# A graph attention pass whose one-hots come from broadcast rows and whose sums get one bank per group

**Trace summary.** The page is one execution under the profiler, slowest core; times in us unless marked ns, Lnnn a source line. Parts: engine busy times, 40 slices in busy tenths (PEclk is TensorE's granted clock), DMA queues, the critical chain, the costliest instruction groups (busy, mean ns, idle before and its releaser), DMA issues. The chain is left out here.

```text
span 12103.0 us, 181510 instructions
## 1 busy us (share of the span) xinstructions
PE 7578.9 (63%) x40572; PEld 6139.0 (51%) x40573; DVE 7713.2 (64%) x20269; ACT 2271.6 (19%) x5837; POOL 6693.9 (55%) x6504
## 2 busy tenths in 40 slices
PE   4888880046666628989100004999957777777498
PEld 4677760046666514445100004999946666666344
DVE  8999991058888881020899996556566666666601
ACT  0111110012222100000100000111135555555100
POOL 0777777777777743000377776555427666666100
PEclk9555555555555559989555556778778888888699
DMA  1000000046666657768366664555623333333277
GB/s 32 2 2 2 2 2 2 20 129 198 198 199 198 192 161 251 270 228 293 113 203 204 204 205 140 145 145 151 139 73 101 99 99 98 100 98 100 22 278 254
DMA packets 1067852, 1618.22 MB, mean 134 GB/s; under 512 B 254180, under 2 KB 808128, under 8 KB 1029024
## 3 DMA queue, kind: packets, MB, share of 16 engines
q1 hardware_dynamic: 498336, 978.40, 24.4%
q0 software_dynamic: 234960, 339.86, 11.1%
q10 hardware_dynamic: 334128, 295.97, 8.2%
HBM read 1208.60 MB, written 404.85 MB: 133 GB/s over the span
## 5 line engine op out<-in xcount | busy, mean ns | idle before, releaser
L1305 POOL DMA_INDIRECT big<-tab_h,idx x1664 | 1870.2, 1124 | 2122.1 <-DMA tab_h<-asrc 1190.6
L2088 POOL DMA_INDIRECT big<-tab_kv,idx x1664 | 1583.9, 952 | 956.0 <-issue 461.9
L888 POOL DMA_INDIRECT by_dst<-x,h x1456 | 1589.0, 1091 | 453.3 <-issue 443.7
L888 POOL DMA_INDIRECT by_src<-big,h x1568 | 1506.5, 961 | 492.7 <-issue 477.8
L1390 DVE SCALAR_TENSOR_TENSOR acc<-big,room,acc 128x1280 f32<-128x1280 f32 (+1 forms) x960 | 1378.8, 1511 | 20.1 <-DMA big<-cells 20.1
L1184 DVE SCALAR_TENSOR_TENSOR acc<-acc,h,banks 128x128 f32<-128x128 f32 x3966 | 1084.8, 341 | 254.7 <-DMA cells<-acc 252.9
L1611 PE MATMUL banks<-big,h 128*128 128x448 f32 x2744 | 1037.4, 541 | 16.8 <-DMA big<-cells 16.8
L1642 DVE COPY acc<-banks 128x448 f32<-128x448 f32 x18 | 11.2, 624 | 1567.3 <-PE banks L1611 1565.8
L1374 PE MATMUL banks<-ident,acc 128*128 128x128 f32 x196 | 34.5, 359 | 1416.0 <-DVE acc L1390 1415.6
L1075 PE MATMUL banks<-we2t,idx 128*128 128x8 f32 x3328 | 758.6, 357 | 104.8 <-ACT big L1115 103.7
L1075 PEld LDWEIGHTS banks<-we2t,idx 128*128 128x128 f32 x3328 | 754.5, 332 | 129.5 <-ACT idx L1110 129.1
(11 more groups left out here) (459 smaller groups left out, 14518.6 us busy)
## 6 DMA issues: line engine op xcount, KB each, us to landing
big<-cells SPq DMA_DIRECT2D x262, 1568.0 KB, 6.4
cells<-acc SPq DMA_DIRECT2D x1985, 64.0 KB, 1.5
cells<-acc ACTq DMA_DIRECT2D x1984, 64.0 KB
big<-cells ACTq DMA_DIRECT2D x196, 640.0 KB, 4.1
head_rows<-big SPq DMA_DIRECT2D x416, 264.0 KB, 4.0
big<-head_rows SPq DMA_DIRECT2D x208, 528.0 KB, 3.9
acc<-w_rows SPq DMA_DIRECT2D x208, 512.0 KB
room<-cells SPq DMA_DIRECT2D x32, 1568.0 KB
```

The source lines that it names most:

```text
L888: pool.indirect_dma_start(self.target, bass.IndirectOffsetOnAxis(self.slots[:, t:t + 1], axis=0), self.rec[:, t, :], None).then_inc(self.s ...
L1305: pool.indirect_dma_start(k.stage[:, m % BODY, :], None, k.tab_h_dram, bass.IndirectOffsetOnAxis(k.idx[:, m:m + 1], axis=0)).then_inc(k.ga ...
L2088: pool.indirect_dma_start(far[:, m % (G * RING), 0:2 * C], None, k.tab_kv_dram, bass.IndirectOffsetOnAxis(k.idx[:, m:m + 1], axis=0)).then ...
```

**Old kernel.**

| what | value |
|---|---|
| median of 3 runs | 12122.32 us (12076.02 to 12154.74) |
| the profiled execution: time, span | 12104.78 us, 12103.0 us |
| the weighted pass in it | about 7436 to 8812 us, 1376 us, 6.6 us for a batch |
| DVE, float one-hots of a batch (L1554), in the pass | 204 seen, 1228 ns each |
| DVE, messages of a batch (L1560) | 207 seen, 1220 ns each |
| DVE, the four small operations of a batch (L1534, L1539, L1543, L1548) | 180 to 196 ns each |
| ACT, copy of the turned one-hots (L1481) | 205 seen, 1024 ns each |
| 8200 to 8500 us: PE, DVE, POOL busy | 294.46, 180.95, 162.15 us of 300 |
| the same stretch: granted PE clock, DMA share, GB/s | 0.80, 0.53, 149 |
| 9000 to 9400 us (a later phase): PE busy, granted clock | 288.44 us of 400, 0.84 |

**Computes.**

```python
h = (x @ W).reshape(N, H, C)                        # H = 4 heads, C = 32
src = jnp.concatenate([edge_index[0], loops])
dst = jnp.concatenate([edge_index[1], loops])
a_src = jnp.einsum('nhc,hc->nh', h, att_src)
a_dst = jnp.einsum('nhc,hc->nh', h, att_dst)
e = jax.nn.leaky_relu(a_src[src] + a_dst[dst], 0.2)
m = jax.ops.segment_max(e, dst, num_segments=N)
e = jnp.exp(e - m[dst])
s = jax.ops.segment_sum(e, dst, num_segments=N)
alpha = e / (s[dst] + 1e-16)
out = jax.ops.segment_sum(h[src] * alpha[:, :, None], dst, num_segments=N)
```

**Change tried.** Three things change. First, both forms of the one-hots are made by DVE, in bfloat16, from destination numbers (0 to 127 or the padding, all exact in it). The turned form (node by edge) is compared from rows of destination numbers that a transfer spreads to all 128 partitions; the straight form is compared in a layout of pairs, and ACT turns it back to the float layout that the sums' multiplication reads. PE's turning and its PSUM banks go. The table of values per node is split in three bfloat16 pieces, so that the lookup runs in bfloat16 on 24 columns instead of float on 8, and DVE adds the three pieces. Second, DVE's order in a turn: one-hots and messages come ahead of the additions. Third, the four groups of a batch have four banks. The rows of destination numbers are made once, in the maximum phase, by 13 PE transposes in groups of at most four, ACT copies and one store.

```diff
+    k.loc_rows_dram = nc.dram_tensor("loc_rows", (T, P), BF16, kind="Internal").ap()
...
+            turns = [(lo, min(4, T // P - lo)) for lo in range(0, T // P, 4)]
...
+                if m == STRIPS:
+                    for u, (lo, count) in enumerate(turns):
+                        act.wait_ge(flipped, u + 1)
+                        act.activation(k.loc_tile[:, lo * P:(lo + count) * P], k.psum[u][:, 0:count * P], ACT.Copy)\
+                            .then_inc(rowed, 1)
+                    act.wait_ge(rowed, len(turns))
+                    act.dma_start(k.loc_rows_dram.rearrange("(m t) p -> t m p", t=P),
+                                  k.loc_tile.rearrange("t (m p) -> t m p", p=P)).then_inc(rows_kept, 16)
...
         @block.sync
         def _(sp):
+            def place(b):
+                if b >= BATCH:
+                    sp.wait_ge(crossed, b - BATCH + 1)
+                sp.dma_start(places[b % BATCH], k.loc_rows_dram[b * WIDTH:(b + 1) * WIDTH, :]
+                             .rearrange("t p -> (t p)").partition_broadcast(P)).then_inc(placed[b % BATCH], 16)
...
+                if b + 3 < BATCHES:
+                    place(b + 3)
...
         @block.scalar
...
-                    act.wait_ge(turned, b + 1)
-                    wait(act, looked, b - 1)
-                    act.activation(hot_t[r % 2], tb[r % 2], ACT.Copy).then_inc(copied, 1)
+                    act.wait_ge(marked, b + 1)
+                    wait(act, matched, (b - BATCH + 1) * BATCH)
+                    act.activation(k.hots[:, slots(r), :].rearrange("p (o i) c -> p o i c", i=2),
+                                   mark[r % 2].rearrange("p (o c i) -> p o i c", c=P, i=2), ACT.Copy)\
+                        .then_inc(hot, 1)
...
         @block.tensor
...
-                            ins = pe.matmul(agg[u % 2][:, 0:A1], k.hots[:, m, :], k.rows[:, m, :],
+                            ins = pe.matmul(agg[u][:, 0:A1], k.hots[:, m, :], k.rows[:, m, :],
...
-                if has(0):
-                    b = i * BATCH + r
-                    pe.wait_ge(hot, b + 1)
-                    wait(pe, copied, b - 1)
-                    for t in range(WIDTH):
-                        ins = pe.transpose(tb[r % 2][:, t * P:(t + 1) * P], k.hots[:, slots(r).start + t, :], k.ident[:, :])
-                    ins.then_inc(turned, 1)
...
         @block.vector
...
-                        dve.wait_ge(added, g + 2)
+                        dve.wait_ge(added, g + 4)
...
+                if has(0):
+                    b = i * BATCH + r
+                    wait(dve, looked, b - 1)
+                    dve.wait_ge(placed[r], i * 16 + 16)
+                    dve.tensor_scalar(hot_t[r % 2], places[r], k.row[:, 0:1], None, ALU.is_equal).then_inc(crossed, 1)
+                    wait(dve, hot, b - 1)
+                    hots = mark[r % 2].rearrange("p (o c i) -> p o c i", c=P, i=2)
+                    pair = k.loc_pair[:, bass.ds(b * WIDTH, WIDTH)].rearrange("p (o i) -> p o i", i=2)
+                    ramp = k.ramp_pair[:, :, :].unsqueeze(1).to_broadcast([P, WIDTH // 2, P, 2])
+                    dve.tensor_tensor(hots, ramp, pair.unsqueeze(2).to_broadcast([P, WIDTH // 2, P, 2]), ALU.is_equal)\
+                        .then_inc(marked, 1)
+                if has(3):
+                    b = i * BATCH + (r - 3)
+                    dve.wait_ge(weighed, b + 1)
+                    rows = k.rows[:, slots(r - 3), 0:C].rearrange("p t (h c) -> p t h c", h=H1)
+                    wts = k.rows[:, slots(r - 3), C:A1].unsqueeze(3).to_broadcast([P, WIDTH, H1, D1])
+                    dve.tensor_tensor(rows, rows, wts, ALU.mult).then_inc(ready, 1)
                 add(0)
                 if has(2):
                     b = i * BATCH + (r - 2)
+                    pieces = vb[r % 2][:, 0:WIDTH * look].rearrange("p (t f q) -> p t f q", f=2 * H1, q=3)
                     dve.wait_ge(looked, b + 1)
+                    wait(dve, lowered, b)
+                    dve.tensor_reduce(values, pieces, AX.X, ALU.add).then_inc(valued, 1)
...
-                if has(0):
-                    b = i * BATCH + r
-                    wait(dve, matched, (b - BATCH + 1) * BATCH)
-                    ramp = k.ramp[:, :].unsqueeze(1).to_broadcast([P, WIDTH, P])
-                    mine = k.loc[:, bass.ds(b * WIDTH, WIDTH)].unsqueeze(2).to_broadcast([P, WIDTH, P])
-                    dve.tensor_tensor(k.hots[:, slots(r), :], ramp, mine, ALU.is_equal).then_inc(hot, 1)
```

More of the change, by code:

```diff
@@ L210, in allocate @@
     k.top_scale = k.wk[:, 512:512 + H1]
+    half = WIDTH * P // 2
+    at = BATCH * WIDTH * (A1 + P)
+    spots = [at + r * half for r in range(3)] + [STRIPS * MAX_STRIP + BODY * A1]
+    k.places = [k.big[:, spot:spot + half].bitcast(BF16) for spot in spots]
+    at = 2 * WIDTH * P + NB * 12 + 5 * WIDTH * H1
+    k.loc_pair = room[:, at:at + T // 2].bitcast(BF16)
+    k.loc_tile = room[:, 0:T // 2].bitcast(BF16)
+    at = 2 * WIDTH * P
+    k.near = room[:, at:at + NB * 12].bitcast(BF16).rearrange("p (b f q) -> p b f q", f=2 * H1, q=3)
     k.rows = k.big[:, 0:BATCH * WIDTH * A1].rearrange("p (m c) -> p m c", c=A1)
@@ L1293, in _ @@
             dve.memset(k.loc[:, T:T + G], PAD)
+            if which == "dst":
+                dve.tensor_copy(k.loc_pair, rec[:, :, 1])
 def gather_quad(k, pool, kept, z, first):
@@ L1324, in maximum_phase @@
     kept = [k.sem(f"{n}kept{q}") for q in range(QUARTERS)]
-    tabled, taken, turned, reduced = (k.sem(n + s) for s in ("tabled", "taken", "turned", "reduced"))
+    tabled, taken, turned, reduced, flipped, rowed, rows_kept = (k.sem(n + s) for s in (
+        "tabled", "taken", "turned", "reduced", "flipped", "rowed", "rows_kept"))
     link = Link(k.sem(n + "step"))
@@ L1363, in _ @@
                     act.wait_ge(taken, (m - STRIPS + 1) * H1)
+                if m == STRIPS:
[6 more added lines that the diff above has]
+                                  k.loc_tile.rearrange("t (m p) -> t m p", p=P)).then_inc(rows_kept, 16)
                 load(m)
+            act.wait_ge(rows_kept, 16)
         @block.tensor
         def _(pe):
+            for u, (lo, count) in enumerate(turns):
+                for m in range(lo, lo + count):
+                    ins = pe.transpose(k.psum[u][:, (m - lo) * P:(m - lo + 1) * P], k.loc[:, m * P:(m + 1) * P],
+                                       k.ident[:, :])
+                ins.then_inc(flipped, 1)
+            pe.wait_ge(rowed, len(turns))
             for q, (c, h, b, width) in enumerate(folds):
@@ L1406, in weighted_phase @@
 def weighted_phase(nc, k):
-    hot, turned, copied, looked, summed, leaned, lowered, scored, weighed, ready, matched, added = (
-        k.sem("gat_" + n) for n in ("hot", "turned", "copied", "looked", "summed", "leaned", "lowered", "scored",
-                                    "weighed", "ready", "matched", "added"))
+    marked, hot, crossed, looked, valued, summed, leaned, lowered, scored, weighed, ready, matched, added = (
+        k.sem("gat_" + n) for n in ("marked", "hot", "crossed", "looked", "valued", "summed", "leaned", "lowered",
+                                    "scored", "weighed", "ready", "matched", "added"))
+    placed = [k.sem(f"gat_placed{r}") for r in range(BATCH)]
     loaded = [k.sem(f"gat_loaded{r}") for r in range(BATCH)]
@@ L1414, in weighted_phase @@
     blocks = k.block_of["dst"]
-    near = k.nodev[:, :, :].rearrange("p b c -> p (b c)")
-    hot_t = [k.chunk_room[:, r * WIDTH * P:(r + 1) * WIDTH * P] for r in range(2)]
-    at = 2 * WIDTH * P
+    near = k.near[:, :, :, :].rearrange("p b f q -> p (b f q)")
+    half = WIDTH * P // 2
+    hot_t = [k.chunk_room[:, r * half:(r + 1) * half].bitcast(BF16) for r in range(2)]
+    mark = [k.chunk_room[:, (2 + r) * half:(3 + r) * half].bitcast(BF16) for r in range(2)]
+    at = 2 * WIDTH * P + NB * 12
+    values = k.chunk_room[:, at:at + WIDTH * 2 * H1].rearrange("p (t f) -> p t f", f=2 * H1)
+    at += WIDTH * 2 * H1
+    places = k.places
     sums = k.chunk_room[:, at:at + WIDTH * H1].rearrange("p (t h) -> p t h", h=H1)
@@ L1420, in weighted_phase @@
          for r in range(2)]
-    tb, vb, agg = k.psum_pair[0:2], k.psum[4:6], k.psum[6:8]
-    look = 2 * H1
+    agg, vb = k.psum[0:4], k.psum[4:6]
+    look = 2 * H1 * 3
+    idle_rows = k.ramp_pair[:, :, :].rearrange("p c i -> p (c i)").unsqueeze(1).to_broadcast([P, 2, 2 * P])
     def block_numbers(eng, first):
@@ L1456, in _ @@
         def _(sp):
+            def place(b):
[3 more added lines that the diff above has]
+                             .rearrange("t p -> (t p)").partition_broadcast(P)).then_inc(placed[b % BATCH], 16)
             late = 0
+            for b in range(3):
+                place(b)
             for b in range(BATCHES):
@@ L1489, in step @@
                     pe.wait_ge(ready, b + 1)
+                    pe.wait_ge(hot, b + 1)
                     for u in range(BATCH):
@@ L1499, in step @@
```

(33 more changed lines are left out.)

**Effect.** The edit saved 4.5% of the run time.

The changed kernel took 11558.98 us (median of 8 runs, 11516.25 to 11590.42), the kernel before 12111.42 us (median of 8, 12035.54 to 12154.74). The ratio is 0.9545, with a 95% interval of 0.9512 to 0.9578: faster by 4.5%, or 552 us between the medians.

A forecast was written before the change was run, and what follows sets the result against it. The pass, 1376 us, was taken as bound by PE; lanes between 4.1 and 4.4 us gave 4.95 us a batch, 1030 us, 346 less; with 8 us back for rows, 12122 - 338 = 11784 us, range 11690 to 11930.

The forecast's parts named there:

- the pass's time: Weighted pass: four lanes between 4.1 and 4.4 us don't mesh perfectly, so 4.95 us a batch, 1030 us, 346 less.
- The one-hots in pairs: DVE in the pass: pair form gains 0.64 us a batch, half of the 1.23 us that 2048 elements took.
- the turned ones: DVE in the pass: the turned form of the one-hots gains an estimated 0.4 us a batch.
- the sum of the pieces: DVE in the pass: adding the pieces of the looked-up values gains 0.3 us a batch.
- DVE's busy time: DVE in the pass: from 4.0 to 4.1 us a batch, 4.6 with waits inside its chain.
- POOL's gathers: POOL in the pass: 4 x (1.12 + 0.24) = 5.4 us a quad, 160 quads, so no end under about 870 us.
- the transfers: Transfers in the pass: 256 KB more a batch on some 980, engine time from 3.4 to about 4.3 us.
- Lookups in bfloat16: PE in the pass: eight at 0.127 us make 1.0 us a batch where 1.9 stood; PE left with 4.3.
- the turnings: PE in the pass: the change takes their 366.8 us off PE, which was taken as the bound.
- The rival that didn't come: Pass: PE granted half its clock, sums 5.0 us, batch 7.1, ending near 12220 us; no chance of its own given.
- the step that failed: Whole kernel: 346 us less in the pass, 8 us given back for making rows: 12122 - 338 = 11784 us.

**Why the prediction was wrong, and where it was right.**

**The main cause of the 552 us.** Two things made them. The weighted pass fell from 1375.6 to 1033.1 us, 343 us, chiefly by DVE's new order (with the old one it took 1382.6 us). The attend phase behind it, not touched, fell from 2286.4 to 2123.4 us, 163 us, as its loop no longer fetched its code anew in every round. Some 50 us more in the profiled pair lie in the phase that writes the cells, which took between 1871.5 and 1956.5 us for the same code in other executions and tells nothing of the change.

**Right: the pass's time.** The prediction put a batch at 4.95 us and the pass at 1030 us; they were 4.97 and 1033. The one-hots in pairs were put at 0.64 us and took 0.68, the turned ones at 0.4 and took 0.52, the sum of the pieces at 0.3 and took 0.35. DVE's busy time, put at 4.1 us a batch, is 339.29 / 400 x 4.97 = 4.2, and with the 0.5 us that it stood idle ahead of the turned one-hots it comes near the 4.97. POOL's gathers stayed at 1.11 us each, and the transfers, put at 4.3 us of a batch, filled 0.81 of 4.97 = 4.0 us.

**Mis-sized: PE.** Lookups in bfloat16 were put at 1.0 us a batch, from an earlier multiplication of 0.127 us with its load. Eight took 97.5 / 200 = 0.49 us. PE was busy 287.55 / 400 x 4.97 = 3.6 us of a batch and not 4.3, and since DVE had become the bound this moved nothing.

**Right in the sum, wrong in the reason: what the gain is for.** The prediction reckoned by how full each engine is, as if less work on PE were the gain and the order of DVE's work a detail. With the new one-hots and lookups alone, order and banks as before, the pass took 1411.9 us: PE was busy 60% of the time where it had been full, and the pass got 36 us longer. In that order DVE makes the messages last in a turn. Before the change PE turned one-hots meanwhile, and began the sums 0.56 us in the mean after the messages were ready, for 0.14 without the turnings; so the turnings, which the prediction took off PE as 366.8 us of its bound, cost some 90 us by an estimate from these means. Without them PE waited 2.7 us for the messages, DVE then 1.6 us for PE's first product, and the granted clock fell from 0.77 to 0.54, so that the sums of a batch took 3.9 us for 3.1. Four banks with the old order gave 1382.6 us, the new order with two banks 1165.0, both together 1033.1. The order is what carries the gain: it makes one turn's messages while PE multiplies another's, 247 us with two banks and 350 us with four. The banks are worth 132 us more once the additions stand last, and 29 us before, which is within what the old pass varied by (1350.8 to 1381.5 us). The order alone on the kernel before was not tried (its one-hots share slots with the sums of the same turn), nor were the lookups apart from the one-hots. Code transfers have no part in it: 13 fell into the pass before the change and 15 in all four forms of it.

**The rival that didn't come.** The prediction's way to the other side was that PE, no longer full, would be granted half its clock. In the changed kernel it was granted 0.77, PE being busy 72%. The half clock did come with the old order, where PE stood idle 2.7 us at a stretch: 0.54 with two banks and with four. With the new order and two banks it was 0.61, PE being busy 77% with waits of 0.8 us in the mean. The Trainium skill, in "TensorE: Matmul & The Clock Gate", section "Part 1: The HAM clock gate (the "warmup" mystery)", has two levels, 1.2 and 2.4 GHz, and lets PE's recent busyness choose between them; with the two levels the trace agrees, 0.54 being nearly all at the lower, but the busy share of a stretch doesn't tell which it gets, as 0.77 at 72% and 0.61 at 77% show.

**Wrong: the step that failed.** The sum took every phase outside the pass as it was, "12122 - 338 = 11784", and gave the change no way to reach them but 8 us for making the rows. Without the attend phase's 163 us the median would be 11722 us, inside the range. What reached it was the length of the code. The attend loop of DVE is 274 instructions long; in the kernel before, each of its 51 rounds brought about five transfers of 8 KB of code, and after the branch back DVE executed nothing for 3.0 us and, five instructions on, for another 2.1 us. After the change the two gaps are 0.3 and 0.02 us. The change lengthens DVE's code ahead of that loop by 41 instructions. With the code moved by 28 memsets of one column, which do nothing else, the kernel before lost its code transfers in that phase (21 for 271), the phase fell from 2286.4 to 2130.9 us and the kernel took 0.9882 of its time (0.9819 to 0.9945). Moved by 128 and by 256 instructions the phase stayed slow, 2292.3 and 2294.8 us (one execution each). A DRAM tensor of the change's size in the same place did nothing (1.0014).

The Trainium skill has this in "Runtime: NRT & Kernel Launch", section "Instruction fetch mechanics": an engine holds two pages of code, and a taken branch to code outside them must fetch its page first. The trace agrees in kind, a stall and transfers at the branch back. In the size it differs: the page gives pieces of 16 KiB, 256 instructions, while here each transfer on this queue had 8 KB, a shift of 128 instructions left the loss as it was, and two of the gaps in a round lie 128 instructions apart.

What is shown is that the place of VectorE's code made 155 us in the kernel before. That the changed kernel's gain there is the same thing follows from its 20 code transfers and its short gap at the branch; it was not put back to a slow place, and this stays open. With another 228 and 484 instructions ahead of the loop, which put it 269 and 525 behind its old place, its phase took 2127.3 and 2125.4 us. Every slow run lies a multiple of 128 instructions from the kernel before and no fast run does, so a period of 128 fits them all, but which of the other places are slow was not measured. Open too are the 14 us less between the maximum phase and the pass.

**What to carry to other kernels.**

When two engines hand work to each other in a loop, work taken from the fuller one may only have filled a wait for the other: here the same saving on PE gained nothing in the old order with two banks (the pass was 36 us longer), and the pass was 343 us shorter in the new one with a bank for each product in flight. Draw the turn with its waits, and don't only add up busy times. And in a kernel with loops of some hundreds of instructions, look at the code transfers in the profile: where they come with every round, a few idle instructions ahead of the loop can win more than a change to it (155 us for 28 of them here), and any change ahead of it can win or lose that by accident, so compare phase by phase before a gain is put down to the edit.

**What the runs showed of the hardware.**

- Code transfers of 8 KB, five for each round of a DVE loop of 274 instructions, cost about 3 us a round net (155 us over 51 rounds) when the loop lay badly, and almost none came (21 in the phase for 271) when it lay 28 instructions further on. The gaps of a round, 3.0 us at the branch and 2.1 us after the fifth instruction, were partly made up behind them. Shifts by 128 and 256 changed nothing.
- PE's granted clock was 0.77 at 72% busy, 0.61 at 77% busy with waits of 0.8 us in the mean, and 0.54 at 60% busy with gaps of 2.7 us.
- 1024 comparisons took DVE 0.52 us on bfloat16 rows against one value for each partition, 0.68 us as pairs against pairs, and 1.23 us as floats.
- A bfloat16 lookup with 128 x 128 weights and 24 columns took 0.06 us of PE's busy time (97.5 us over 1600), where two float passes of 8 columns took 0.24 us (399.6 us over 1640 pairs).
- One phase with the same code and data took from 1871.5 to 1956.5 us in eleven executions; its transfers ran at 192 GB/s in the kernel before and at 197 in the changed one.
